# The scatters of the first sort take turns on two semaphores, at most two under way at a time

**Profile.** How to read it: one execution, slowest core, us unless ns; L and a number is a source line. 1 busy time by engine, 2 the same in 40 slices (tenths; PEclk the granted TensorE clock), 3 DMA queues, 4 the chain that set the end, 5 groups by cost and what they waited for, 6 DMA issues and landing times.

```text
span 398.2 us, 6279 instructions
## 1 busy us (share of the span) xinstructions
PE 380.1 (95%) x1853; PEld 281.6 (71%) x1853; DVE 268.7 (67%) x755; ACT 224.4 (56%) x447; POOL 220.0 (55%) x214
## 2 busy tenths in 40 slices
PE   6989897999999998999999999999999999999995
PEld 4776445989898887877667677667677676776772
DVE  5976896535343645449679689599597697766573
ACT  3483995554545478678574474664654734823321
POOL 4427677676532452356737638539358268267352
PEclk9565999999999999999999999999999999999999
DMA  8998311250012000060540510600601501404200
GB/s 232 244 295 330 97 43 54 84 166 21 26 40 90 21 22 19 21 232 28 207 113 1 199 42 0 240 0 6 236 0 30 211 0 51 189 0 154 88 26 27
DMA packets 26400, 38.70 MB, mean 97 GB/s; under 512 B 2640, under 2 KB 22608, under 8 KB 23936
## 3 DMA queue, kind: packets, MB, share of 16 engines
q1 hardware_dynamic: 24224, 33.87, 26.3%
q0 software_dynamic: 2144, 4.44, 3.4%
HBM read 29.22 MB, written 9.08 MB: 96 GB/s over the span
## 4 chain that ended last, share of the span: by engine, by line
PE 70%; DVE 16%; ACT 6%; issue 4%; DMA 2%; POOLq 0%; POOL 0%; DVEq 0%; ACTq 0%
PE ps L967 11%; PE ps L858 7%; PE ps L958 6%; PE ps L957 6%; PE ps L956 6%; PE ps L838 4%; PE ps L840 4%; PE ps L839 4%; PE ps L868 4%; PE ps L942 3%; PE ps L779 3%; PE ps L895 2%; PE ps L763 2%; DVE score L1394 2%; DVE pr L1391 2%
## 5 line engine op out<-in xcount | busy, mean ns | idle before, releaser
L440 POOL TENSOR_TENSOR gu<-gu 128x512 f32<-128x512 f32 x64 | 84.1, 1318 | 86.7 <-DVE gu L1470 81.5
L956 PE MATMUL ps<-xc_round,w_round 128*128 128x512 f32 x144 | 82.9, 575 | 0.6 <-DVE gu L1458 0.5
L654 ACT ACTIVATE gu<-gu 128x512 f32<-128x512 f32 x64 | 40.3, 630 | 75.3 <-DVE gu L1470 75.2
L967 PE MATMUL ps<-gu,w2s 128*128 128x512 f32 x144 | 73.5, 593 | 0.5 <-POOL gu L440 0.5
L404 POOL DMA_INDIRECT home_y<-sorted_sb,home x35 | 34.1, 974 | 52.2 <-ACT sorted_sb L581 46.7
L958 PE MATMUL ps<-xc_round,w_rest 128*128 128x512 f32 x144 | 57.0, 396 | 0.0
L957 PE MATMUL ps<-xc_rest,w_round 128*128 128x512 f32 x144 | 56.7, 394 | 0.0
L1470 DVE TENSOR_TENSOR gu<-ps,w_raw 128x512 f32<-128x512 f32 x64 | 43.8, 687 | 19.0 <-PE ps L958 18.4
L1320 DVE TENSOR_TENSOR sx_rest<-ps,sx_round 128x128 fp32r<-128x128 f32 x35 | 10.2, 291 | 52.7 <-ACT sx_round L567 52.6
L394 POOL DMA_INDIRECT sorted_rows<-sorted_sb,slot x32 | 34.8, 1089 | 18.9 <-DVE slot L1231 9.8
L576 ACT COPY h0T<-ps 128x512 f32<-128x512 f32 x35 | 20.6, 588 | 42.2 <-PE ps L868 42.1
(11 more groups left out here) (202 smaller groups left out, 767.0 us busy)
## 6 DMA issues: line engine op xcount, KB each, us to landing
w_raw<-score_rows SPq DMA_DIRECT2D x8, 1024.0 KB, 5.6
sorted_sb<-score_rows SPq DMA_DIRECT2D x4, 1024.0 KB, 4.5
w0d<-score_rows SPq DMA_DIRECT2D x4, 1024.0 KB, 6.9
sorted_rows<-zero_rows SPq DMA_DIRECT2D x1, 2358.0 KB, 18.1
xa<-in_x SPq DMA_DIRECT2D x8, 256.0 KB, 4.7
w_raw<-in_gate_up SPq DMA_DIRECT2D x1, 2048.0 KB, 16.0
xnT<-home_y SPq DMA_DIRECT2D x8, 256.0 KB, 6.4
out_x<-xa SPq DMA_DIRECT2D x7, 256.0 KB, 2.4
```

What stands on the lines that cost most here:

```text
L440: pool.tensor_tensor(gu[:, e % RING, 1, :], gu[:, e % RING, 0, :], gu[:, e % RING, 1, :], ALU.mult).then_inc(s["m_h"], 1)
L654: nc.scalar.activation(gu[:, e % RING, 0, :], gu[:, e % RING, 0, :], ACT.Silu).then_inc(s["m_sg"], 1)
L956: pe.matmul(bank, w13_round[:, c], xc_round[par][:, :], start=True, stop=False)
L967: pe.matmul(ps[:, 3, :], w2s[:, w * P:(w + 1) * P], gu[:, e % RING, 1, :], start=(e == 0), stop=(e == E1)).then_inc(s["m_y"], 1)
```

**Old kernel.**

- median of 3 runs: 398.63 us (397.52 to 2134.58)
- the profiled execution's own time: 400.21 us
- its span: 398.2 us
- mean granted TensorE clock: 0.968
- PE busy: 380.1 us (95%)
- POOL busy: 220.0 us (55%)
- the 32 scatters (L394), busy: 34.8 us
- the chain that ended last: PE 70%, DVE 16%, ACT 6%, issue 4%, DMA 2%

**Computes.**

```python
def _L0_ffn_ref(x, macro_w, micro_w, gate_w, up_w, down_w):
    macro_scores = sigmoid(xf @ macro_w)               # 4 groups, the best one is taken
    mv, mi = _topk_normalized(macro_scores, 1)
    micro_scores = sigmoid(einsum('td,gde->tge', xf, micro_w))
    uv, ui = _topk_normalized(micro_scores, 2)         # both experts of the group
    w = (macro_full[:, :, None] * micro_full).reshape(T, 8)
    gate = silu(einsum('td,edf->tef', xf, gate_w))
    up = einsum('td,edf->tef', xf, up_w)
    return einsum('te,tef,efd->td', w, gate * up, down_w)
...
x = x + _L0_attn_ref(_layernorm(x)) * silu(_L0_ffn_ref(_layernorm(x)))
```

**Modification.** Each part of the sort has two semaphores (lanes) in place of one. Scatter i of a part adds to lane i mod 2, and before it is issued GpSimd waits until that lane has reached 16 times i // 2, that is, until all earlier scatters on the lane have landed. SyncE waits for the final values of both lanes before it loads the sorted rows.

```diff
+LANES = 2
...
-        scattered = [sem(f"scattered{h}") for h in range(PARTS)]
+        scattered = [[sem(f"scattered{h}_{i}") for i in range(LANES)] for h in range(PARTS)]
+
+        def lane_free(eng, lanes, i):
+
+            wait(eng, lanes[i % LANES], 16 * (i // LANES))
+            return lanes[i % LANES]
+
+        def landed(eng, lanes, n):
+            for i, lane in enumerate(lanes):
+                wait(eng, lane, 16 * ((n - i + LANES - 1) // LANES))
...
-                sp.wait_ge(scattered[h], 16 * PT[h])
+                landed(sp, scattered[h], PT[h])
                 sp.dma_start(sorted_sb[:, n, :], rows_t[:, n, :]).then_inc(sorted_in[h], 16)
...
-                for t in range(P0[h], P0[h] + PT[h]):
+                for i, t in enumerate(range(P0[h], P0[h] + PT[h])):
+                    lane = lane_free(pool, scattered[h], i)
                     pool.indirect_dma_start(
                         sorted_rows, bass.IndirectOffsetOnAxis(ap=slot[:, t:t + 1], axis=0),
-                        rows[:, t, :], None).then_inc(scattered[h], 16)
+                        rows[:, t, :], None).then_inc(lane, 16)
```

**Effect.** The edit cost 2.4% of the run time.

The changed kernel took 409.16 us (median of 10 runs, 407.26 to 410.48) against 399.97 us for the kernel before (median of 10; one of them took 2134.58 us, the others 397.52 to 400.71). The ratio is 1.0242, 95% interval 1.0213 to 1.0271: slower by 2.4%. The profiled execution took 407.74 us, its span is 405.8 us (398.2 before), its mean granted clock 0.970.

The account below looks back on a forecast made before the run. TensorE was taken to bound the kernel, with the scatter chain beside it. A second batch 2.1 us late, plus 1 to 4 us within it, stalls TensorE about 4.4 us, giving 403.0 us, range 400.0 to 407.5.

Parts of the forecast that it names:

- the price of the stall: TensorE's wait for the second load: stalls as long as the load is late, 3 to 6 us, about 4.4 us.
- Where the path lies: Chain beside TensorE: the second load has no slack, lands 3 to 6 us late, TensorE stalls as long, nothing wins it back.
- The first batch: GpSimd's first scatters: the last one at about 48 us instead of 43.8, second batch starting at 49.3, 2.1 us late.
- First load still in time: First load of sorted rows: lands at about 54.4 us, still before TensorE wants it at 57.32.
- The second batch: GpSimd's 20 later scatters: median landing 2.7 us, pair limit 2.6 to 3.0, adding 0.05 to 0.2 us each, 1 to 4 us.
- The start that the prediction counted from: Second batch's start in the earlier trace: 47.12 us, after the first batch's last scatter was issued at 43.81.
- The way to the other side: Second load: held scatters free the DMA engines, it runs in say 6 us, not 8.3; end about 1 us earlier, near 397.5.

**Why the prediction was wrong.**

The main cause of the slowdown is the limit of two scatters under way, by its waits ("holds") ahead of scatters. With the two added semaphores but no wait ahead of a scatter the kernel took 399.54 us, with four under way 400.72, with two 409.16. The holds fall in both batches of scatters. The second load of the sorted rows, which starts when the second batch has landed, is issued at 81.8 us; it was issued at 76.5 in the trace of the kernel before and at 72.9 without the holds. TensorE stands still for 6.06 us until it lands, and then works at half clock for most of a slot (its work on one sorted tile), 1.8 us more.

The prediction's 403.0 us was 4.4 us of stall on top of the 398.6 us then known for the kernel before. The loss measured was 9.2 us, 409.16 against 399.97. The step that failed is the price of the stall: the prediction counted the stall alone and made it 4.4 us, where the traces show 5.9, and it put what comes behind the stall at nothing, where they show 1.8. The kernel before's own median, 1.3 us higher in the larger number of runs, adds to the miss.

- **Where the path lies: right.** The prediction said that the second load had no slack and that TensorE would stall for as long as it came late, 3 to 6 us. The load landed near 90.7 instead of 84.8 us, 5.9 us late, and TensorE's stall grew by 5.9 us. Behind the next slot both kernels take the same 310 us to the end, so nothing was won back, as predicted. The direction, slower, was right as well. Of the 1.5 us by which the stall was over 4.4, 1.0 comes from the first batch and 0.6 from the load itself, which took 8.9 us instead of 8.3; the second batch grew a little less than the 2.3 us that the prediction's sum leaves for it.
- **The first batch: right in kind, too small in size.** The prediction put the last scatter of the first batch at about 48 us and the start of the second at 49.3, 2.1 us late. It was 49.00 and 50.26, 3.1 us late. It let the landings fall fast after the third scatter; but that scatter took 5.0 us to land (34.16 to 39.16), and the fifth was held until 39.43.
- **First load still in time: wrong, without effect on the end by itself.** The prediction had the first load of sorted rows land at 54.4 us, ahead of TensorE's need at 57.3. It landed near 56.0, and TensorE had stood ready for it for 3.0 us. TensorE came early not by the holds: without them it also wanted these rows earlier, at 53.56. That this is due to the higher granted clock early in both traces (0.79 in the stretch 12 to 20 us, against 0.50 in that of the kernel before) is argued, not shown. The end is set by the landing of the second load, which came later in any case.
- **The second batch: right in size, wrong in its reasoning.** An added 1 to 4 us was predicted, from a median landing of 2.7 us that costs a little at each scatter. The batch grew by 2.05 us, from 27.12 to 29.17, so the size fits by luck: for the most part it came from two holds of 1.66 and 1.86 us, behind single landings of 4.9 and 3.9 us. A median hides these; under the limit the longest landings pay.
- **The term left out: the clock behind the stall.** The prediction counted the stall and nothing after it. In 6.06 us of idling the granted clock fell from full to half, and the next slot took 4.65 us instead of 2.85, 1.8 us. With matmuls of zeros in the wait the clock stayed full and the slot took 2.85 us, with the load as late. The stall at 5.9 and this term make 7.7 us, where the prediction had 4.4.
- **The start that the prediction counted from was not the usual one.** In the trace of the kernel before, the second batch waited for its slots until 47.1 us, behind a mean granted clock of 0.70 in the first 40 us. The prediction let this gap take up half of the first batch's delay. In the trace without holds the second batch started at 43.80, without a gap. Measured from there the first batch's holds cost 6.5 us (50.26 - 43.80) and the second's 2.5 us. Alone, the first batch's holds gave 406.15 us and the second's 402.93. Most executions of the kernel before had a higher mean clock (0.979 or more in 17 of 27) than its two traces (0.968 and 0.970), so for them the gap was probably smaller; no trace of one shows it.
- **The way to the other side did not come.** It was that held scatters leave the DMA engines freer and let the second load run in 6 us. The load took 8.9 us in the changed kernel, 8.3 and 9.8 in two traces of the kernel before, and 9.5 without holds.

Two things stay open. The spans of the traces before and after differ by 7.6 us and the medians by 9.2. Against the trace without holds the span differs by 10.2, and the median by 9.6; executions of one kernel differ by about 3 us, and one trace of each can't divide the rest. And what decides the granted clock of the first 40 us was not settled: it was 0.50 in the stretch 12 to 20 us in both traces of the kernel before and 0.79 or more in the six of kernels with added semaphores, but the mean clocks of the executions that were not traced do not part the kernels in this way.

The smallest landing of a scatter was 2.3 us after its issue. The Trainium skill, DMA: Bandwidth & Descriptors, Anatomy of one DMA, puts the fixed part of a DMA issued by GpSimd at about 2.0 us, most of it the wait until the write is confirmed. The 2.3 us agree with the size; what they consist of no run here shows.

**What to carry to other kernels.**

In these runs a limit on how many scatters are under way held them by 0.1 us at most as long as the landing time was under limit times issue period. The period is 1.26 us, so two bear 2.5 us and four bear 5.0, while landings ran from 2.3 to 6.3 us in the kernel before; a limit of two made the kernel 9.2 us slower and a limit of four 1.4. Size it by the longest landings in the busiest stretch, not by the median. Where the chain ends in a stall of TensorE, add the work behind it at half clock; here that was 1.5 to 2.5 us behind stalls of 2.7 us or more. And before a gap in one trace is counted as slack, compare that trace with other executions: the gap here stood behind a granted clock lower than in most of them.

**What the runs showed of the hardware.**

- At TensorE's wait for the second load its granted clock stayed full behind waits of 1.28, 1.60 and 1.65 us and fell to half behind 2.68, 3.88, 4.00 and 6.06 us. The slot behind took 1.5 to 2.5 us more; the amount did not grow with the wait (2.5 us behind 3.88, 1.8 behind 6.06). At an earlier wait, for VectorE, the clock stayed full behind 1.99 and 2.07 us in two traces and fell behind 2.13 us in a third, so the length of the wait alone may not decide it.
- A scatter of 67 KB (128 rows of 131 floats) landed in 2.3 us where little else was on the DMA engines, in 4.7 to 6.3 us where their share was 0.98 or more, and in 4.9 us beside the first load of 590 KB. A held scatter started 0.27 us after the landing it waited for, no longer than the gap of 0.30 us that stands between unheld ones, so the wait itself added nothing that the traces show.
